# Splitting the experts' down product into three fp32r products, with the weights split ahead of the loop

### What is the reference?

```python
dense_gate = jnp.zeros((N, N_EXPERTS), probs.dtype).at[jnp.arange(N)[:, None], topk_i].add(topk_p)
out = jnp.zeros_like(xf)
for eid in range(N_EXPERTS):                       # 8 experts, D_MODEL 256, D_FF 512
    xe = xf * dense_gate[:, eid:eid + 1]
    gu = xe @ gate_up_w[eid].T
    gate, up = jnp.split(gu, 2, axis=-1)
    hidden = jax.nn.silu(gate) * up
    out = out + hidden @ down_w[eid].T
return x + out.reshape(B, S, D)
```

### Which lines change?

The down product becomes three fp32r products: high rows by high weights, high rows by low weights, low rows by high weights. ScalarE now copies the high part of the transposed hidden rows, as the first thing of a step, and VectorE subtracts to get the low part. The down weights of all eight experts are split once: ScalarE casts all eight high parts ahead of the loop, four amid the gating and four after the gated rows are written, GpSimd subtracts for the first four experts before its first gather, and VectorE for the other four at the end of steps 0 and 1. The high parts lie where x_nat and x_tr lie, the low parts lie over the down weights themselves.

```diff
+        down_hi = core.x_rounded[:].rearrange("p (e k n) -> p e k n", e=EXPERTS, k=KF)
+        down_lo = weights.down_rounded[:]
+        KEPT = EXPERTS // 2
...
+        hidden_hi, hidden_lo = (core.shared_rounded[:, start:start + FF].rearrange("p (k t) -> p k t", k=KF)
+                                for start in (D + 2 * FF, 5 * D + 3 * FF))
+
+        def expert_columns(split, x):
+            return split[:, x].rearrange("p k n -> p (k n)") if isinstance(x, int) else split[:, bass.ds(x, 1), :, :].rearrange("p a k n -> p (a k) n")
...
@@ gpsimd, ahead of the loop
+                for x in range(KEPT):
+                    pool.wait_ge(down_hi_ready, x + 1)
+                    nc.gpsimd.tensor_tensor(expert_columns(down_lo, x), weights.down[:, x].rearrange("p k n -> p (k n)"),
+                                            expert_columns(down_hi, x).bitcast(F32), ALU.subtract).then_inc(down_first_ready, 1)
...
@@ tensor, step
                     if u2 is not None:
-                        pe.wait_ge(hidden_tr_copied, u2 + 1)
+                        if at(u2, 0):
+                            pe.wait_ge(down_first_ready, KEPT)
+                            pe.wait_ge(down_lo_ready, EXPERTS - KEPT)
+                        pe.wait_ge(hidden_lo_ready, u2 + 1)
                         need(pe, down_copied, u2)
-                        for k in range(KF):
-                            last = nc.tensor.matmul(core.ps_y[:, 0:D], hidden_tr[:, k, :],
-                                                    weights.down[:, bass.ds(y, 1), k, :].rearrange("p a n -> p (a n)"),
-                                                    start=(k == 0), stop=(k == KF - 1))
+                        for i, (values, w) in enumerate(((hidden_hi, down_hi), (hidden_hi, down_lo), (hidden_lo, down_hi))):
+                            columns = expert_columns(w, y)
+                            for k in range(KF):
+                                last = nc.tensor.matmul(core.ps_y[:, 0:D], values[:, k, :], columns[:, k, :],
+                                                        start=(i == 0 and k == 0), stop=(i == 2 and k == KF - 1))
                         last.then_inc(down_ready, 1)
...
@@ scalar, ahead of the loop
+                act.wait_ge(weights.loaded, 16 * weights.LOADS)
+                act.wait_ge(scaled_ready, GROUPS_OF_TILES)
+                act.wait_ge(doubled_ready, TILES // DOUBLED)
+
+                def split_high(x):
+                    nc.scalar.copy(expert_columns(down_hi, x), weights.down[:, x].rearrange("p k n -> p (k n)")).then_inc(down_hi_ready, 1)
...
                     act.wait_ge(gates_ready, i + 1)
+                    if i == 1:
+                        for x in range(KEPT):
+                            split_high(x)
...
+                act.wait_ge(gated_written, 16 * 2 * GROUPS_OF_TILES)
+                for x in range(KEPT, EXPERTS):
+                    split_high(x)
                 act.wait_ge(sources_ready, 1)
...
@@ scalar, step: ahead of the casts of the weights
+                    if u2 is not None:
+                        act.wait_ge(hidden_tr_ready, u2 + 1)
+                        need(act, down_ready, u2)
+                        nc.scalar.copy(hidden_hi[:], core.ps_c.rearrange("p (k t) -> p k t", k=KF)).then_inc(hidden_hi_ready, 1)
...
@@ vector, step
                     if u2 is not None:
-                        dve.wait_ge(hidden_tr_ready, u2 + 1)
-                        need(dve, down_ready, u2)
-                        apart(dve, core.dve_waited)
-                        nc.vector.tensor_copy(hidden_tr, core.ps_c.rearrange("p (k t) -> p k t", k=KF)).then_inc(hidden_tr_copied, 1)
+                        dve.wait_ge(hidden_hi_ready, u2 + 1)
+                        nc.vector.tensor_tensor(hidden_lo[:], core.ps_c.rearrange("p (k t) -> p k t", k=KF), hidden_hi[:].bitcast(F32),
+                                                ALU.subtract).then_inc(hidden_lo_ready, 1)
...
+                    if at(t, 0) or at(t, 1):
+                        first = KEPT + t * (EXPERTS - KEPT) // 2
+                        for x in range(first, first + (EXPERTS - KEPT) // 2):
+                            dve.wait_ge(down_hi_ready, x + 1)
+                            nc.vector.tensor_tensor(expert_columns(down_lo, x), weights.down[:, x].rearrange("p k n -> p (k n)"),
+                                                    expert_columns(down_hi, x).bitcast(F32), ALU.subtract).then_inc(down_lo_ready, 1)
```

More of the change, by code:

```diff
@@ L118, in __init__ @@
         self.sem_ctx, self.stage_sems = ctx, []
+        with ExitStack() as same_place:
+            self.x_rounded = self.sb(same_place, "x_rounded", [P, 2 * TILES * D], F32R)
         self.x_nat = self.sb(ctx, "x_nat", [P, TILES, D])
@@ L123, in __init__ @@
         self.wide_weights = self.sb(ctx, "wide_weights", [P, KD, NQ * HD])
+        with ExitStack() as same_place:
+            self.shared_rounded = self.sb(same_place, "shared_rounded", [P, 4 * SEQ], F32R)
         self.shared = self.sb(ctx, "shared", [P, 4 * SEQ])
@@ L2076, in __init__ @@
         self.gate_up = core.sb(ctx, "ex_gate_up", [P, EXPERTS, KD, 2 * FF])
+        with ExitStack() as same_place:
+            self.down_rounded = core.sb(same_place, "ex_down_rounded", [P, EXPERTS, KF, D], F32R)
         self.down = core.sb(ctx, "ex_down", [P, EXPERTS, KF, D])
@@ L2151, in stage_experts @@
         rows_in, rows_out = ([flat[:, i * D + 3 * FF:(i + 1) * D + 3 * FF] for i in pair] for pair in ((1, 2), (3, 4)))
-        hidden_tr = flat[:, D + 2 * FF:D + 3 * FF].rearrange("p (k t) -> p k t", k=KF)
+        down_hi = core.x_rounded[:].rearrange("p (e k n) -> p e k n", e=EXPERTS, k=KF)
+        down_lo = weights.down_rounded[:]
+        KEPT = EXPERTS // 2
         gated_rows = nc.dram_tensor("gated_rows", (2 * N, D), F32).ap()
@@ L2173, in stage_experts @@
         gate_ready, hidden_ready = sem("gate_ready"), sem("hidden_ready")
-        hidden_tr_ready, hidden_tr_copied = sem("hidden_tr_ready"), sem("hidden_tr_copied")
+        hidden_tr_ready, hidden_hi_ready, hidden_lo_ready = sem("hidden_tr_ready"), sem("hidden_hi_ready"), sem("hidden_lo_ready")
+        down_hi_ready, down_lo_ready, down_first_ready = sem("down_hi_ready"), sem("down_lo_ready"), sem("down_first_ready")
         down_ready, down_copied, scattered = sem("down_ready"), sem("down_copied"), sem("scattered")
@@ L2361, in step @@
                         pe.wait_ge(hidden_ready, u2 + 1)
-                        need(pe, hidden_tr_copied, u2)
+                        need(pe, hidden_lo_ready, u2)
                         for k in range(KF):
@@ L2414, in _ @@
                             last.then_inc(gated_ready, 1)
+                act.wait_ge(gated_written, 16 * 2 * GROUPS_OF_TILES)
+                for x in range(KEPT, EXPERTS):
+                    split_high(x)
                 act.wait_ge(sources_ready, 1)
-                act.wait_ge(gated_written, 16 * 2 * GROUPS_OF_TILES)
                 act.wait_ge(summed_written, 16 * (TILES // DOUBLED + 1))
```

### What did one profiled run look like?

How to read it: one execution, slowest core, us unless ns; L and a number is a source line. 1 busy time by engine, 2 the same in 40 slices (tenths; PEclk the granted TensorE clock), 3 DMA queues, 4 the chain that set the end, 5 groups by cost and what they waited for, 6 DMA issues and landing times. The chain is left out here.

```text
span 1376.4 us, 24979 instructions
## 1 busy us (share of the span) xinstructions
PE 1186.4 (86%) x8059; PEld 868.3 (63%) x8060; DVE 865.8 (63%) x1528; ACT 763.2 (55%) x2082; POOL 586.3 (43%) x616
## 2 busy tenths in 40 slices
PE   7888589676899999999999999999898439999991
PEld 4544367455566767777666777776676337888881
DVE  2588799874345545665355555675688666777773
ACT  2498447434555656666455565664366245565652
POOL 1155447656445331431553322200267415666663
PEclk9999789888699999999999999999999658999996
DMA  9100000001010010000100000100730232232325
GB/s 300 40 1 1 0 1 2 1 16 31 17 32 16 16 26 10 14 16 6 42 16 17 16 17 1 47 2 1 269 99 1 74 122 43 46 52 47 50 46 138
DMA packets 42136, 58.27 MB, mean 42 GB/s; under 512 B 6608, under 2 KB 34640, under 8 KB 42032
## 3 DMA queue, kind: packets, MB, share of 16 engines
q1 hardware_dynamic: 34544, 46.70, 11.3%
q0 software_dynamic: 7488, 10.23, 4.6%
HBM read 32.80 MB, written 13.63 MB: 34 GB/s over the span
## 5 line engine op out<-in xcount | busy, mean ns | idle before, releaser
L2016 DVE TENSOR_REDUCE ga_neg_top<-ps 128x1 f32<-128x128 f32 (+7 forms) x256 | 182.0, 753 | 195.2 <-PE ps L1786 194.8
L1897 ACT ACTIVATE ga_e<-ps,ga_neg_top 128x128 f32<-128x128 f32 (+7 forms) x256 | 188.4, 744 | 7.6 <-DVE ga_neg_top L2016 6.8
L1906 ACT COPY ga_e_tr<-ps 128x512 f32<-128x512 f32 (+3 forms) x192 | 92.2, 480 | 174.4 <-PE ps L1795 171.7
L1795 PE MATMUL ps<-ident,ga_e 128*128 128x128 f32 x1152 | 165.1, 278 | 0.9 <-DVE ga_e_tr L2024 0.8
L1811 PE MATMUL ps<-ga_e_tr,ga_v 128*64 128x256 f32 x1152 | 151.7, 391 | 4.1 <-ACT ga_att L1914 4.1
L1795 PEld LDWEIGHTS ps<-ident,ga_e 128*128 128x128 f32 x1152 | 123.3, 142 | 28.0 <-ACT ga_e L1897 14.7
L2024 DVE COPY ga_e_tr<-ps 128x128 f32<-128x128 f32 (+3 forms) x192 | 105.9, 552 | 35.1 <-PE ps L1795 34.8
L1971 POOL TENSOR_TENSOR ga_q_lo<-shared,ga_q_hi 128x1024 fp32r<-128x1024 f32 x15 | 35.6, 2370 | 176.1 <-ACT ga_q_hi L1887 176.1
L2566 DVE TENSOR_TENSOR ex_w_lo<-ex_gate_up,ex_w_hi 128x1024 fp32r<-128x1024 f32 x78 | 92.4, 1226 | 26.6 <-ACT ex_w_hi L2426 26.4
L1811 PEld LDWEIGHTS ps<-ga_e_tr,ga_v 128*64 128x64 f32 x1152 | 72.5, 136 | 49.0 <-issue 23.4
L2426 ACT CAST ex_w_hi<-ex_gate_up 128x1024 fp32r x78 | 77.9, 1046 | 23.7 <-issue 16.4
(11 more groups left out here) (330 smaller groups left out, 2721.4 us busy)
## 6 DMA issues: line engine op xcount, KB each, us to landing
shared<-shared SPq DMA_DIRECT2D x80, 128.0 KB, 2.3
ex_gate_up<-in_ex_gate_up SPq DMA_DIRECT2D x1, 8192.0 KB, 24.3
ex_down<-in_ex_down SPq DMA_DIRECT2D x1, 4096.0 KB, 35.7
x_tr<-in_x_tr SPq DMA_DIRECT2D x4, 512.0 KB, 7.0
x_nat<-in_x SPq DMA_DIRECT2D x1, 2048.0 KB, 11.7
gated_rows<-shared SPq DMA_DIRECT2D x8, 256.0 KB, 2.2
gated_rows<-x_tr SPq DMA_DIRECT2D x8, 256.0 KB, 2.3
x_tr<-summed_rows SPq DMA_DIRECT2D x8, 256.0 KB, 5.1
```

What stands on the lines that cost most here:

```text
L1795: last = nc.tensor.transpose(ps_tr[n % 2][:, (kb - k0) * P:(kb - k0 + 1) * P], e[half][t % 2][:, kb * P:(kb + 1) * P], core.ident[:])
L1897: nc.scalar.activation(e[half][t % 2][:, 0:blocks(t) * P], ps_scores(t, half), ACT.Exp, bias=neg_top[t % 2][:, half:half + 1], accum_out=s ...
L1906: nc.scalar.copy(e_tr[g % 2][:, k0:k1, half, t % 2 * P:(t % 2 + 1) * P], ps_tr[n % 2][:, 0:(k1 - k0) * P].rearrange("p (k t) -> p k t", t= ...
L2016: nc.vector.tensor_reduce(neg_top[t % 2][:, half:half + 1], ps_scores(t, half), AX.X, ALU.max, negate=True).then_inc(top_ready, 1)
```

### How long did it take before?

| | |
|---|---|
| median of 3 runs | 1375.88 us (1375.2 to 1377.66) |
| profiled execution | span 1376.4 us |
| TensorE (PE) busy | 1186.4 us, 86% |
| VectorE (DVE) busy | 865.8 us, 63% |
| ScalarE (ACT) busy | 763.2 us, 55% |
| GpSimd (POOL) busy | 586.3 us, 43% |
| 1240 to 1300 us, in the experts' loop: PE busy | 59.41 of 60 us, 296 records, granted clock 1.00 |
| the same stretch: DVE, ACT, POOL busy | 45.23, 35.94, 40.98 us |
| PE matmul records of one tile of the loop | 26 (2 + 12 + 8 + 4) |
| Silu on ACT, 128x512 from PSUM | 0.59 us |
| casts of the weights on ACT (L2426), 128x1024 | 1.046 us each, 78 |
| low parts of the weights on DVE (L2566), 128x1024 | 1.226 us each, 78 |
| ACT idle ahead of the loop's first cast | 7.32 us, until DVE had ex_source (L2547) |

### Faster or slower?

Run time went up by 1.5%.

The changed kernel takes 1397.56 us (1396.38 to 1398.05, 4 runs) against 1376.62 us (1375.2 to 1377.66, 4 runs) for the kernel before beside it: 20.9 us slower, a ratio of 1.0146 with a 95% interval of 1.0128 to 1.0163.

The account below looks back on a forecast made before the run. The prediction took a ring over TensorE, ScalarE and VectorE, 5.7 to 6.0 us a tile against 5.25, to bound the loop: 17 to 28 us more, plus 2 to 5 us ahead of it; forecast 1399 us, range 1387 to 1409.

Parts of the forecast that it names:

- The forecast of 1399 us, slower: Whole kernel: 1399 us forecast, range 1387 to 1409, with 0.89 on slower.
- TensorE needs 0.3 us less a tile: Down product in the experts' loop: twelve fp32r steps about 1.45 us against 1.89, saving 11 us in 39 tiles.
- The ring of 5.7 to 6.0 us: Experts' loop: transposes, ScalarE's copy, casts, low parts, hidden product in a cycle, against 5.25 us; adds 17 to 28 us.
- the gap between ScalarE's copy and its casts: Term of the loop's ring: 0.1 to 0.4 us between ScalarE's copy of the hidden rows and its weight casts.
- the 0.71 us of issue ahead of the casts before: Issue idle shown by ScalarE's casts in the loop before, cited for the 0.1 to 0.4 us gap.
- the hand-over from transposes to the copy: Term of the loop's ring: from transposes to ScalarE's copy 0.90 us, usually 0.84.
- The work ahead of the loop, 2 to 5 us: Ahead of the loop and first two steps: ScalarE's eight casts and VectorE's four subtractions cost 2 to 5 us.
- The slack of ScalarE: Ahead of the loop: ScalarE had 7.3 us of slack, where it gets eight casts of 1.05 us.
- The way to the other side: Loop rival: casts' register load overlaps the copy, hand-overs shrink, TensorE limits at 4.9 us, 1367 us; faster by over 0.2%: 0.07.

### Why was the prediction right in its sum, and wrong in two of its terms?

The main cause of the slower time is an order between engines, not the new product: the change made ScalarE copy the high part of the transposed hidden rows before it casts the next expert weights, and that ties transposes, ScalarE's copy, its casts, VectorE's low parts and the hidden product into a ring of 5.63 us that each tile must run through. With ScalarE's copy alone put into the kernel before, and the product left as it was, the kernel took 1388.74 us against 1377.63, and a tile 5.64 us, the same as in the changed kernel. With that copy taken back to VectorE, and twelve fp32r passes kept, the changed kernel's loop gave back 9.5 of the 12.6 us that it had lost. The second cause lies ahead of the loop, where GpSimd's four subtractions held up VectorE's routing: with the splits of the down weights alone put in, the kernel took 1385.93 us. 11.1 and 8.3 us make 19.4 of the measured 20.9 us.

1. **The forecast of 1399 us, slower.** It measured 1397.56 us. The total is closer than its terms: the loop was put at 17 to 28 us and cost 12.6, the work ahead of it was put at 2 to 5 us and cost 8.2. The two misses lie on opposite sides and in part cancel, which is luck. The terms also add up to 1395 to 1409 us, with the middle at 1402; nothing in the working says why the forecast stands at 1399, under that middle.

2. **"TensorE needs 0.3 us less a tile."** The size is right. The twelve fp32r passes start about 0.12 us apart and take 1.66 us where the eight passes of before took 1.89. A step in which TensorE waits for nothing is 5.21 us long in the kernel before (1229.62 to 1234.83) and 4.92 us (1245.05 to 1249.97, where 4.9 was forecast) in a kernel with the twelve passes in which VectorE makes the copy and GpSimd's index copies are left out. None of it reaches the end, as TensorE stands idle for a tenth of the loop: 53.64 us busy of 60, where it was 59.41.

3. **The ring of 5.7 to 6.0 us, 17 to 28 us over the loop.** The mechanism is right and its size too high. From the starts in the changed kernel it is 0.70 (transposes to ScalarE's copy) + 0.72 (copy to casts) + 1.19 (casts to low parts) + 2.28 (low parts to the hidden product) + 0.74 (product to the next transposes) = 5.63 us. The sizes that came out lower are the gap between ScalarE's copy and its casts, 0.13 us at the low end of the 0.1 to 0.4 allowed (the 0.71 us of issue ahead of the casts before seems to pass beside the copy now), and the hand-over from transposes to the copy, 0.70 to 0.76 where 0.84 to 0.90 was taken. The kernel before was a little slower too than I had read it: 5.30 us from gather to gather, not 5.25. The difference of 0.34 us over 38 tiles is 12.7 us beside the 12.6 that the loop lost. Part of this agreement is chance: with ScalarE's copy alone the period is the same and the loop lost 11.0 us; the other 1.6 us lie in its first five tiles, where the changed kernel has four subtractions of VectorE.

4. **The work ahead of the loop, 2 to 5 us.** This is the term that was mis-sized, and its reason was missed: I counted ScalarE's casts against its slack and four subtractions of VectorE, and left GpSimd's subtractions out as if they ran beside VectorE for nothing. VectorE's steps of 0.18, 0.18, 0.18 and 1.49 us became 2.04, 2.27, 2.27 and 3.59 us, each held until one subtraction of GpSimd (2.32 us) had ended. With the subtractions taken from GpSimd, and ScalarE's casts left in place, the steps fell back to 0.18 and 1.49 us and the first gather came as early as in the kernel before. The slack of ScalarE was misjudged too, though this cost nothing: it still had 5.34 us to wait before the loop's first cast, but only since the routing it waited for came 8.2 us late. With GpSimd's subtractions on VectorE the routing was in time, and ScalarE's last four casts, which had waited until the gated rows were written, held the loop's first cast back until 2.45 us after the first gather, where it had started 0.37 us ahead of it. The Trainium skill, in "SBUF — State Buffer", section "Who interferes with whom", says that VectorE's casts, tensor_scalar operations and two-input operations from SBUF can contend with GpSimd for a port pair, that whoever issues first holds it for its whole instruction while the other blocks, and that tensor_reduce on this chip does not contend. The trace agrees: the three kinds were held, while the TENSOR_REDUCE that ran as GpSimd began took 0.42 us as before, and GpSimd's subtraction begun beside it was no longer than the next ones (2.31 us from start to start).

5. **The way to the other side, 1367 us with TensorE as the limit at 4.9 us.** It rested on the ring coming loose, and the runs show that this would not have been enough. With the ring opened (VectorE makes the copy, the low part of the hidden rows is left out) and all twelve passes kept, the kernel took 1388.72 us; its loop was still 3.1 us longer than before, at 5.39 us a tile. The next limit was GpSimd's chain of copies, gather and add: without its two index copies the same kernel took 1379.22 us, at 5.16 us a tile. What holds the last 0.2 us above TensorE's 4.92 was not taken apart; ScalarE waits 20.9 us there for adds to land. In the changed kernel the same copies taken out moved the time only to 1396.16 us, so it is the ring that binds there. Even with ring and index copies both gone the kernel was not faster, as the 8.2 us ahead of the loop stood against a loop 6.6 us shorter than before.

### What carries over to other kernels?

Before a copy moves to another engine, write down the ring it closes: start to start, from the first engine round to it again, each term from a row of the trace. If that sum is over the present period, the move costs the difference per tile, whatever it saves on the busiest engine; the kernel before had 5.30 us a tile here and the ring has 5.63. And work put on GpSimd in an "idle" stretch is not free when VectorE's short steps are the path there: each can wait out a whole GpSimd instruction, as the steps of 0.18 us did that took 2.04 to 2.27. Slack, too, is to be read against the time at which the work it waits for would come if nothing else were late: ScalarE's 5.34 us of it here were borrowed from an 8.2 us delay elsewhere.

### What did the runs show of the hardware that was not expected?

GpSimd and VectorE hold each other up in both directions. VectorE's 0.18 us casts became 2.04 to 2.27 us beside GpSimd's subtractions, and GpSimd's copy of one integer per partition, 0.20 us with VectorE idle, lasted up to 1.82 us beside VectorE's subtractions of the weights; the one of 1.49 us ended 0.02 us after them. One length stays open: in the changed kernel the copy of the gather's index starts 0.03 us before a VectorE subtraction ends (1241.98 and 1242.01), and still lasts 0.77 us though VectorE is then idle.

The twelve fp32r passes over 256 columns, each with a weight load of 0.19 us by its record, still start about 0.12 us apart, so the loads run beside the matmuls and beside each other. The fp32r passes over 512 columns of the gate and up product start about 0.23 us apart with loads of the same 0.19 us: here the pace goes by the columns and not by the load.
